# Segment softmax sum by source node: scatter with addition into four tables, or a scatter into sorted rows and a walk over them

**Profile.** How to read it: one execution, slowest core, us unless ns; L and a number is a source line. 1 busy time by engine, 2 the same in 40 slices (tenths; PEclk the granted TensorE clock), 3 DMA queues, 4 the chain that set the end, 5 groups by cost and what they waited for, 6 DMA issues and landing times. The chain is left out here.

```text
span 23966.8 us, 311357 instructions
## 1 busy us (share of the span) xinstructions
PE 12699.0 (53%) x55210; PEld 11927.8 (50%) x55211; DVE 11329.8 (47%) x37267; ACT 3840.4 (16%) x15455; POOL 18017.8 (75%) x16788
## 2 busy tenths in 40 slices
PE   2333333577777753333333777777734444444443
PEld 2333333577777743333333777777634444444443
DVE  4555555566666655555555666666631111111112
ACT  1222222000000000000000444444411111111111
POOL 6777777677777777777775777777568888888886
PEclk6555555555555555555555555555555555555555
DMA  3222222200000012222223444444345555555555
GB/s 56 53 53 53 53 53 53 39 7 7 7 7 7 7 39 59 58 59 58 59 59 62 107 108 107 107 108 107 78 78 88 86 86 88 86 87 86 88 86 86
DMA packets 2287839, 1542.28 MB, mean 64 GB/s; under 512 B 1826392, under 2 KB 1962088, under 8 KB 2287320
## 3 DMA queue, kind: packets, MB, share of 16 engines
q1 hardware_dynamic: 1342938, 1131.76, 17.1%
q0 software_dynamic: 908096, 396.19, 17.0%
q10 hardware_dynamic: 36288, 9.94, 0.2%
HBM read 1397.32 MB, written 138.94 MB: 64 GB/s over the span
## 5 line engine op out<-in xcount | busy, mean ns | idle before, releaser
L755 POOL DMA_INDIRECT rows<-hop,idx x6656 | 6304.4, 947 | 2065.7 <-issue 2060.2
L1411 POOL DMA_INDIRECT scattered<-rows,idx x3328 | 5255.9, 1579 | 1087.2 <-issue 887.5
L911 PE MATMUL sums<-rows,onehot 128*128 128x16 f32 x13312 | 3134.0, 376 | 3612.2 <-DMA rows<-hop,idx 3557.8
L911 PEld LDWEIGHTS sums<-rows,onehot 128*128 128x128 f32 x13312 | 2963.9, 328 | 3897.4 <-DVE acc L874 2682.7
L755 POOL DMA_INDIRECT rows<-nodes,idx x3328 | 3202.7, 962 | 1049.5 <-issue 998.9
L755 POOL DMA_INDIRECT rows<-in_x,idx x3328 | 3140.0, 944 | 1065.9 <-issue 912.7
L874 DVE TENSOR_TENSOR acc<-acc,sums 128x16 f32 (+1 forms) x9984 | 1882.1, 189 | 4150.3 <-PE sums L911 2844.8
L1451 PE MATMUL pa<-side,onehot 128*128 128x65 f32 x6656 | 1630.7, 424 | 3244.6 <-ACT side L1497 3243.6
L1451 PEld LDWEIGHTS pa<-side,onehot 128*128 128x128 f32 x6656 | 1486.5, 328 | 3379.8 <-ACT side L1497 1821.0
L1435 DVE TENSOR_TENSOR onehot<-bcast,src_col 128x512 f32<-128x512 f32 x832 | 576.2, 693 | 5243.1 <-PE pa L1451 5243.1
L911 PE MATMUL sums<-side,onehot 128*128 128x65 f32 x6656 | 1614.4, 421 | 2566.2 <-ACT side L784 2504.2
(11 more groups left out here) (265 smaller groups left out, 12690.9 us busy)
## 6 DMA issues: line engine op xcount, KB each, us to landing
bcast<-lane SPq DMA_DIRECT2D x833, 512.0 KB
bcast<-src_rows SPq DMA_DIRECT2D x832, 512.0 KB, 4.6
onehot<-in_edge_attr SPq DMA_DIRECT2D x3328, 32.0 KB
rows<-hop,idx POOLq DMA_INDIRECT x6656
scratch<-in_edge_attr SPq DMA_DIRECT2D x3328, 32.0 KB
rows<-in_x,idx POOLq DMA_INDIRECT x3328
rows<-nodes,idx POOLq DMA_INDIRECT x3328
scattered<-rows,idx POOLq DMA_INDIRECT x3328, 3.3
```

Of the source, the lines that this page charges most:

```text
L755: pool.indirect_dma_start(out=rows[:, k % RING, 0:width], out_offset=None, in_=table, in_offset=bass.IndirectOffsetOnAxis(ap=idx[:, k:k + ...
L911: nc.tensor.matmul(sums[:, j % SUMS, 0:width], onehot[:, j % (2 * GROUP), :], of, start=True, stop=True).then_inc(s.matmuls, 1)
L1411: pool.indirect_dma_start(out=d.scattered[t], out_offset=bass.IndirectOffsetOnAxis(ap=idx[:, k:k + 1], axis=0), in_=rows[:, k % RING, 0:FX ...
```

**Timings so far.**

| | before |
|---|---|
| median of 3 runs | 24008.29 us |
| the profiled execution | 23968.6 us |
| its span | 23966.8 us |
| PE, PEld busy | 12699.0, 11927.8 us |
| DVE, ACT busy | 11329.8, 3840.4 us |
| POOL busy | 18017.8 us |
| mean granted TensorE clock | 0.508 |

**Task.**

```python
x = layernorm(x + segment_sum(x[src] * edge_weight, dst))
x = layernorm(x + gcn_conv(gcn_conv(x, W1, b1), W2, b2))      # both sum over dst
x = layernorm(x + attention(x, edge_attr, src, dst))           # sums over dst
# the last layer: row = src, col = dst
sq = segment_sum(edge_weight ** 2, row)
ea = edge_weight / maximum(sqrt(sq), 1e-12)[row]
ex = exp(beta * ea - segment_max(...)[row])
a = ex / (segment_sum(ex, row) + 1e-16)
out = (1 + eps) * xn + segment_sum(a[:, None] * xn[col], row)  # xn: rows of unit length
return layernorm(x + out)
```

**Modification.** The message rows get 66 columns: 64 features, the weight, and the source node's number. `sorted_rows` in DRAM has one row for every edge. Beforehand, the second hop counts edges by block of source nodes (99 bins, each for the four positions in a group), and `after_hops` turns the counts into the first place of each bin. In `scatter_walk` the place of each edge is that start plus the number of earlier edges in its bin: `count_bins` finds these numbers for a group with two matmuls of 396 columns, and VectorE adds, selects by the one-hot bins and reduces. GpSimd then writes each step's 128 rows to their places without addition. The matmul that merged equal sources, the broadcast of the source numbers and the second hop's marking are gone, and so are the four tables with their clearing and summing. `sorted_sums`, which is new, walks over the sorted rows in 3328 tiles of 128 rows, and sums them into the block of source nodes in `acc` by one-hot matmuls.

The core of the diff; lines of the old walk that are left out stand in the listing above, and blank lines are left out too:

```diff
...
+    d.sorted_rows = dram("sorted_rows", [S * P, ROW])
+    d.spent = dram("spent", [RING // GROUP, 1])
+    d.src_block_of = dram("src_block_of", [S], I32)
+    d.src_tile_of = dram("src_tile_of", [S], I32)
+    d.src_first_of = dram("src_first_of", [S])
...
+        bins = [bcast_flat[:, r * GROUP * BINS:(r + 1) * GROUP * BINS] for r in range(4)]
+        bin_starts = dots[:, :, :, :].rearrange("p s h f -> p (s h f)")[:, 0:KINDS * BINS]
+        places = onehot[:, :, :].rearrange("p s e -> p (s e)")[:, 0:KINDS * BINS]
+        sorted_in = scratch[:, 0:CS * ROW].rearrange("p (s f) -> p s f", f=ROW)
+        side_flat = side[:, :, :].rearrange("p s f -> p (s f)")
+        relative = col[:, 0:1, 0:CS].rearrange("p o s -> p (o s)")
...
+                            if kind == "plain_bins":
+                                dve.wait_ge(s.bins_counted, i * (BODY // GROUP) + (k // GROUP + 1))
+                                make_bins(bass.ds(i * BODY + k, GROUP), slot)
...
-                                if kind == "plain_dups":
-                                    half = k // (2 * GROUP) % 2
-                                    if j % (2 * GROUP) == 0:
-                                        dve.wait_ge(s.src_loaded[half], i * 32 + 16 * (k // RING + 1))
-
-                                    m = j % (2 * GROUP)
-                                    nc.vector.scalar_tensor_tensor(
-                                        earlier_twins[:, :], bcast[:, half, m * P:(m + 1) * P],
-                                        src_col[:, bass.ds(i * BODY + j, 1)], earlier[:, :],
-                                        ALU.is_equal, ALU.mult,
-                                        accum_out=scratch[:, bass.ds(i * BODY + j, 1)]).then_inc(s.dup_counted, 1)
-                                    dve.wait_ge(s.dup_counted, i * BODY + (RING + j + 1))
+                            if kind == "plain_bins":
+                                pe.wait_ge(s.bins_made, i * (BODY // GROUP) + (k // GROUP + 1))
+                                nc.tensor.matmul(hist[:, 0:KINDS * BINS], ones[:, :], bins[k // GROUP % 2],
+                                                 start=False, stop=False).then_inc(s.bins_counted, 1)
...
+        def make_bins(at, r):
+            return nc.vector.tensor_tensor(
+                bins[r].rearrange("p (s b) -> p s b", b=BINS),
+                lanes_near[:, 0:BINS].unsqueeze(1).to_broadcast([P, GROUP, BINS]),
+                src_block_col[:, at].unsqueeze(2).to_broadcast([P, GROUP, BINS]),
+                ALU.is_equal).then_inc(s.bins_made, 1)
...
         def scatter_walk():
+            groups = BODY // GROUP
             with nc.Block() as block:
                 @block.gpsimd
                 def _(pool):
+                    ready = pool.alloc_register("ready")
+                    pool.reg_mov(ready, 3)
                     with pool.Fori(0, ITS) as _i:
                         for k in range(BODY):
                             if k % GROUP == 0:
+                                pool.wait_ge(s.rows_ready, ready)
                                 pool.reg_add(ready, ready, 1)
                             pool.indirect_dma_start(
+                                out=d.sorted_rows, out_offset=bass.IndirectOffsetOnAxis(ap=idx[:, k:k + 1], axis=0),
+                                in_=rows[:, k % RING, 0:ROW], in_offset=None,
+                            ).then_inc(s.rows_out[k % RING // GROUP], 16)
+                    for q in range(RING // GROUP):
+                        pool.wait_ge(s.rows_out[q], 16 + 16 * GROUP * (S // RING))
+                @block.vector
+                def _(dve):
+                    dve.sem_inc(s.placed, 2)
+                    dve.sem_inc(s.counts_read, 3)
+                    make_bins(slice(0, GROUP), 0)
                     with dve.Fori(0, ITS) as i:
+                        for g in range(groups):
+                            k, half, slot = g * GROUP, g // 2 % 2, g % 2
                             if slot == 0:
                                 dve.wait_ge(s.lane_loaded[half], i * 32 + (32 * ITS + 16 * (k // RING + 1)
                                                                           + (16 if half == 0 else 0)))
                             dve.wait_ge(s.spread, i * BODY + (k + GROUP))
                             nc.vector.tensor_scalar(
                                 onehot2[:, slot * GROUP:(slot + 1) * GROUP, :].rearrange("p s e -> p (s e)"),
                                 bcast2[:, half, slot * GROUP * P:(slot + 1) * GROUP * P], lane_id[:, 0:1], None,
                                 ALU.is_equal).then_inc(s.lane_onehots, 1)
+                            dve.wait_ge(s.bins_counted, i * (2 * groups) + (S // GROUP + 3 + 2 * g + 2))
+                            dve.wait_ge(s.counts_read, i * (3 * groups) + (3 * g + 3))
+                            nc.vector.tensor_tensor(places, hist[:, 0:KINDS * BINS], bin_starts,
+                                                    ALU.add).then_inc(s.counts_read, 1)
+                            nc.vector.tensor_tensor(bin_starts, bin_starts, pa[:, 0:KINDS * BINS],
+                                                    ALU.add).then_inc(s.counts_read, 1)
+                            dve.wait_ge(s.counts_read, i * (3 * groups) + (3 * g + 4))
+                            nc.vector.tensor_tensor(places, places, bins[g % 4], ALU.mult).then_inc(s.counts_read, 1)
+                            dve.wait_ge(s.counts_read, i * (3 * groups) + (3 * g + 6))
+                            dve.wait_ge(s.rows_ready, i * groups + (g + 1))
+                            nc.vector.tensor_reduce(picked[:, slot * GROUP:(slot + 1) * GROUP],
+                                                    places.rearrange("p (s b) -> p s b", b=BINS), AX.X,
+                                                    ALU.add).then_inc(s.placed, 1)
+                            make_bins(bass.ds(i * BODY + (k + GROUP), GROUP), (g + 1) % 4)
+                    dve.wait_ge(s.vec, n.vec)
+                    nc.vector.memset(acc[:, :, 0:FX], 0.0).then_inc(s.vec, 1)
+                    n.vec += 1
                 @block.tensor
                 def _(pe):
+                    def count_bins(r):
+                        for matrix, to in ((earlier, hist), (ones, pa)):
+                            nc.tensor.matmul(to[:, 0:KINDS * BINS], matrix[:, :], bins[r], start=True,
+                                             stop=True).then_inc(s.bins_counted, 1)
                     pe.sem_inc(s.spread, 2 * GROUP)
+                    pe.wait_ge(s.bins_made, S // GROUP + 1)
+                    count_bins(0)
                     with pe.Fori(0, ITS) as i:
+                        for g in range(groups):
+                            k, slot = g * GROUP, g % 2
                             if k % RING == 0:
                                 blocks_of = block_numbers(mybir.EngineType.PE, i * BODY + k)
+                            pe.wait_ge(s.lane_onehots, i * groups + (4 + S // GROUP + 1 + g + 1))
+                            pe.wait_ge(s.rows_ready, i * groups + (g + 1))
                             for j in range(GROUP):
                                 nc.tensor.matmul(
                                     sums[:, slot * GROUP + j, 0:FX], onehot2[:, slot * GROUP + j, :],
                                     xcur[:, bass.ds(blocks_of[(k + j) % RING], 1), 0:FX].rearrange("p o f -> p (o f)"),
                                     start=True, stop=True).then_inc(s.spread, 1)
+                            pe.wait_ge(s.counts_read, i * (3 * groups) + (3 * g + 5))
+                            pe.wait_ge(s.bins_made, i * groups + (S // GROUP + g + 2))
+                            count_bins((g + 1) % 4)
                 @block.scalar
                 def _(act):
+                    act.sem_inc(s.rows_ready, 2)
                     with act.Fori(0, ITS) as i:
+                        for g in range(groups):
+                            k, slot = g * GROUP, g % 2
                             act.wait_ge(s.spread, i * BODY + (3 * GROUP + k))
+                            act.wait_ge(s.rows_out[g % 4], i * (2 * 16 * GROUP) + (16 * GROUP * (k // RING) + 16))
                             for j in range(GROUP):
+                                nc.scalar.activation(rows[:, (k + j) % RING, 0:FX], sums[:, slot * GROUP + j, 0:FX],
+                                                     ACT.Copy, scale=scratch[:, bass.ds(i * BODY + (k + j), 1)])
+                            nc.scalar.activation(
+                                rows[:, k % RING:k % RING + GROUP, FX:ROW].rearrange("p s o -> p (s o)"),
+                                src_col[:, bass.ds(i * BODY + k, GROUP)], ACT.Copy)
+                            act.wait_ge(s.placed, i * groups + (2 + g + 1))
+                            nc.scalar.activation(idx[:, k:k + GROUP], picked[:, slot * GROUP:(slot + 1) * GROUP],
```

(182 more changed lines are left out.)

206 lines of the change are left out of this document (39 added, 167 removed).

**Outcome.** About level: a run takes 0.16% more time than it did.

The changed kernel takes 24049.22 us (median of 19 runs, 24026.24 to 24078.27), the kernel before on the same chips 24012.26 us (19 runs). The ratio is 1.0016, with a 95% interval from 1.0008 to 1.0023: slower by 0.16%, inside the band of 0.2% that was called "the same". The profiled execution took 24062.87 us, its span is 24061.0 us.

What follows compares the result with a forecast made beforehand. The prediction took the placing loop of TensorE and VectorE to bound the writing walk, and the second hop to stay bound by gathers: 24008 - 1100 (writing walk) + 2080 (second walk) - 90 (tables, preparations) = 24,900 us, between 23,850 and 25,700.

Steps and rivals of the forecast that it cites:

- The write without addition is shorter on GpSimd: Writing walk, GpSimd: a plain indirect write takes 1.00 us, against 1.58 us with addition.
- The placing loop, and not GpSimd, sets the pace of the writing walk: Writing walk: the unbuffered loop of bins, matmuls, places and reduction needs 6.3 us per group, GpSimd 5.3 us.
- The loop takes 6.3 us per group: Placing loop: VectorE's five operations 2.9 us, two counting matmuls with fill and semaphores 3.3 us; 5240 us for 832 groups.
- The old walk: Scatter walk before the change: GpSimd 5255.9 us busy and 1087.2 us between scatters, 6343 us or 7.6 us per group.
- GpSimd is close behind: Writing walk: with the same 0.33 us between writes, GpSimd would need 5.3 us per group.
- The walk over the sorted rows takes 2.5 us per group: New second walk: VectorE's one-hot, four dependent additions and register work, beside 1.96 us of TensorE matmuls; 2080 us in all.
- Tables and preparations save 90 us: Outside the walks: dropping the tables' clearing and reading saves about 130 us, small preparations cost about 40.
- The way to a faster kernel that the forecast named: Matmul columns at half price, loop under GpSimd's 5.3 us, second walk 2.1 us per group: about 23,750 us; faster: chance 0.18.

**Why the prediction was wrong: the placing loop was priced too long, about half of it by its clock.**

The main cause of the measured outcome is that two large terms nearly cancel. Writing the messages takes 4417.0 us instead of 6308.8 us, 1891.8 us less, and the new walk over the sorted rows takes 2016.8 us. Another 70 us are saved by not reading tables. The medians of 19 runs differ by 37 us, 0.16% (the two profiled spans by 94.2 us, of which some 30 us arose ahead of the walk, in an execution whose gathers took 947 ns for 944). Forecast was 24,900 us, slower by 4%: writing the messages was to save 1100 us, the new walk to cost 2080.

- **The write without addition is shorter on GpSimd: right.** 1.00 us was forecast, 0.99 us came. Taking the addition alone off the kernel before cut the median write from 1551 to 969 ns and the kernel by 5.8%.
- **The placing loop, and not GpSimd, sets the pace of the writing walk: right.** With half of the writes left out the walk still took 4391 us.
- **The loop takes 6.3 us per group: the step that failed.** It takes 5.31 us, which over 832 groups is 820 us less than forecast. About 440 us of that are the clock. The sum priced matmuls at the clock of 0.50 that the kernel before shows in all its long walks. In the new loop the granted clock averages 0.68: some turns run at 1.00 and take 4.44 us, some at 0.50 and take 5.78 us. The 312 turns that lie wholly at 0.50 take 5.84 us on average; had all been like them, the walk would have been about 832 x 5.84 = 4860 us, an estimate. The other 380 us are a sum that was too large even at the low clock, 6.3 for 5.84 us. In the turn of 5.78 us counting took 3.04 us, not 3.3, and VectorE's five operations 2.74 us, not 2.9, since operations of 0.56 us start 0.47 to 0.49 us apart where nothing is waited for between them; and 3.3 and 2.9 are 6.2, which the forecast had rounded up to 6.3, 83 us for the walk. Whether what TensorE is given in the loop moves this clock was tried: with two useless matmuls per group in its gap the clock rose from 0.69 to 0.77 and the walk fell to 4325 us. What in the loop's rhythm decides it stays open, since with the bins made earlier and no matmul added the clock was 0.76.
- **The old walk: 34 us too long.** The forecast took 6343 us for it, GpSimd's busy and idle time over a window that begins before the walk; it takes 6308.8 us.
- **GpSimd is close behind: right, and it limits what a better loop can bring.** With bins made ahead of the places, so that less of VectorE's work lies in the loop, the walk fell only to 4279 us. That is GpSimd's own time, 3264 us of writes and a gap of 0.305 us behind each, and the kernel took 0.9971 of the time before. The forecast had 5.3 us per group for GpSimd; with the changed kernel's writes of 993 ns it is 5.19 us.
- **The walk over the sorted rows takes 2.5 us per group: right, 2.42 us came.** Forecast were 2080 us, measured 2016.8 us.
- **Tables and preparations save 90 us: somewhat too much.** The tables' reading fell out (70 us). The work ahead of the first write, where the clearing fell out and the preparations came in, is 39 us longer in the profiled execution, but only 2 to 11 us in three variants of the changed kernel that are the same up to there. The balance is then about 60 us.
- **The way to a faster kernel that the forecast named was columns at half the price.** Part of the groups did get just that, but the mean stayed at 5.31 us, above the 5.19 us that GpSimd needs for a group, and the second walk took 2.42 us per group where this way needed 2.1, so the kernel didn't get there.

The Trainium skill, in "TensorE: Matmul & The Clock Gate" (Part 1: The HAM clock gate), says of the clock that "the default state is throttled, and activity releases the throttle". With the two added matmuls the runs agree, 0.77 for 0.69. With the bins made earlier they don't bear it out as plainly: the clock was 0.76 with nothing added and TensorE busy for 65% of the walk.

The Trainium skill, in "FP8 and Floating Point Precision" (TensorE Precision Notes), gives true FP32 as four passes through the array. An estimate from that page, if each pass takes one column per cycle, is 4 x 396 columns at 1.2 GHz = 1.32 us for a call; the trace shows 1.48 us from the first counting matmul to the second (19028.87 to 19030.35 us).

Not tried: a kernel whose TensorE stays at the low clock throughout, which would measure the 4860 us directly, what in the loop sets the clock, and a second walk without its chain of dependent additions.

**What to carry to other kernels.**

Price TensorE's part of a new loop at both clock levels: the clock of the walk that is replaced doesn't carry over to its successor. A GpSimd that shows little waiting isn't proof that it sets the pace; halving its work showed a walk of the same length. And taking the addition out of an indirect DMA is worth 0.58 us per instruction on GpSimd (1940 us for 3328), but the waits between writes to one table then come to light: with them left in, GpSimd's idle time grew by 490 us and the walk gained 1397 us. A wait's line in a profile also holds the gap that the engine leaves anyway, here 0.30 us each time, so a sum of waits is not yet what their removal would bring.

**What the runs showed of the hardware.**

- An indirect write of 128 rows of 65 floats from SBUF takes GpSimd 1551 ns (median) with `compute_op=ALU.add` and 969 ns without; the gathers of the same kernel take 944 ns.
- The addition also costs the DMA engines: between 19000 and 20000 us the software queue moved 17.47 MB in 75454 packets at 30.8% of the engines' time in the kernel before, and 22.57 MB in 21664 packets at 7.0% with the addition taken off.
- The granted clock changes from turn to turn of a loop: 1.00 in one of 4.44 us and 0.50 in one of 5.78 us that began 20 us later. With two more matmuls per group the writing walk took 4325 us at a mean clock of 0.77, beside 4391 us at 0.69 in a kernel with the loop unchanged.
- The busy share alone didn't foretell the clock: the new writing walk had 0.68 with TensorE busy for 71% (3148.11 of 4417 us), but the last 2061 us of the same kernel, nearly all of them the walk over the sorted rows, had 0.50 with 77% (1585.14 us), and with the bins made earlier the writing walk had 0.76 with 65%. What tells them apart wasn't tried.
- GpSimd leaves 0.30 us between two indirect DMAs even where it waits for nothing: 1003.6 us for 3293 writes in the kernel with the bins made earlier, and as much for 3292 with the added matmuls.
